# Two of four Chebyshev products made beside the third gather pass of a graph network kernel

## What was changed

The products of the slot rows of terms 0 and 1 become a job "part" beside the third pass; it writes the 292 sums of each slot row to a new DRAM table, `cheb_parts`. The slots stage loads that table and the terms 2 and 3, multiplies only these two (196 columns and 100 columns), and VectorE adds the product to the loaded part in place. So that the job finds PSUM, the pass uses one PSUM buffer instead of two for its own rows (`lanes=1`), and the job has three product banks instead of four. In the slots stage both copies of turned rows are ScalarE's; ScalarE no longer takes the products there.

```diff
-def hop_pass(..., meets=None, jobs=()):
+def hop_pass(..., meets=None, jobs=(), lanes=LINES):
...
-        rows = [ph.psum(f"rows{n}", [P, 1024])[:, 0:C * EDGE] for n in range(LINES)]
+        rows = [ph.psum(f"rows{n}", [P, 1024])[:, 0:C * EDGE] for n in range(lanes)]
...
-                if b >= LINES:
-                    dve.wait_ge(s["copied"], b - LINES + 1)
+                if b >= lanes:
+                    dve.wait_ge(s["copied"], b - lanes + 1)
...
-            pe.wait_ge(s["copied"], batches - 1)
+            pe.wait_ge(s["copied"], batches - (lanes > 1))
...
         if self.narrow:
-            self.product = [ph.psum(..., [P, 4, P]) for n in range(2)]
+            self.product = [ph.psum(..., [P, 4, P if MIX - self.low <= P else 2 * P]) for n in range(2)]
         else:
-            self.product = [ph.psum(..., [P, 512]) for n in range(4)]
+            self.product = [ph.psum(..., [P, 512]) for n in range(self.banks)]
...
-                if q:
-                    pe.wait_ge(self.sem(ph, "taken"), 4 * (q - 1) + c + 1)
-                into = self.product[c][:, 0:MIX]
+                if 4 * q + c >= self.banks:
+                    pe.wait_ge(self.sem(ph, "taken"), 4 * q + c - self.banks + 1)
+                into = self.product[(4 * q + c) % self.banks][:, 0:MIX]
...
-        hop_pass(nc, k, "cheb3", by_dst, StoreHop(nc, k, cheb_c), cheb_b, k.i_cheb, k.w_cheb, k.f_cheb, k.f_cheb[:, 0:1])
-        sources = [(0, x2_slots), (1, cheb_a), (2, cheb_b), (3, cheb_c)]
-        slot_rows(nc, k, "cheb_slots", ChebRows(nc, k, "ends", False, slots, sources, mid_slots, gram=(total, False), turns=2,
-                                                scatter=(by_dst, mid, k.N - 1), copies=("act", "dve", "act", "dve")))
+        hop_pass(nc, k, "cheb3", by_dst, StoreHop(nc, k, cheb_c), cheb_b, k.i_cheb, k.w_cheb, k.f_cheb, k.f_cheb[:, 0:1],
+                 jobs=(ChebRows(nc, k, "part", False, slots, [(0, x2_slots), (1, cheb_a)], parts, part_out=True, banks=3,
+                                copies=("act", "dve")),), lanes=1)
+        sources = [(2, cheb_b), (3, cheb_c)]
+        slot_rows(nc, k, "cheb_slots", ChebRows(nc, k, "ends", False, slots, sources, mid_slots, part_in=parts, gram=(total, False),
+                                                turns=2, scatter=(by_dst, mid, k.N - 1), copies=("act", "act")))
```

More of the change, by code:

```diff
@@ L658, in _, with hop_pass @@
             finish.scalar_end(ph, act)
-def hop_pass(nc, k, name, side, finish, table, index, weight, scale, fix_scale, meets=None, jobs=()):
+def hop_pass(nc, k, name, side, finish, table, index, weight, scale, fix_scale, meets=None, jobs=(), lanes=LINES):
     batches = k.T // EDGE
@@ L679, in hop_pass @@
         fix = ph.sbuf("fix", [P, C])
-        assert batches % LINES == 0
-        rows = [ph.psum(f"rows{n}", [P, 1024])[:, 0:C * EDGE] for n in range(LINES)]
+        assert batches % lanes == 0 and (lanes > 1 or finish.residual is None)
+        rows = [ph.psum(f"rows{n}", [P, 1024])[:, 0:C * EDGE] for n in range(lanes)]
         factors = [ph.psum(f"factors{n}", [P, 512]) for n in range(2)]
@@ L692, in by_channel @@
         def by_channel(b):
-            return rows[b % LINES].rearrange("p (c t) -> p c t", t=EDGE)
+            return rows[b % lanes].rearrange("p (c t) -> p c t", t=EDGE)
         def by_column(b):
-            return rows[b % LINES].rearrange("p (t c) -> p t c", c=C)
+            return rows[b % lanes].rearrange("p (t c) -> p t c", c=C)
         def arrived(eng, b):
@@ L793, in line @@
                     return tile[:, b % LINES, :, :].rearrange("p c t -> p (c t)")
-                nc.vector.tensor_tensor_scan(line(chain), line(keeps), rows[b % LINES], 0.0, ALU.mult, ALU.add)\
+                nc.vector.tensor_tensor_scan(line(chain), line(keeps), rows[b % lanes], 0.0, ALU.mult, ALU.add)\
                   .then_inc(s["chained"], 1)
@@ L1344, in __init__ @@
     def __init__(self, nc, k, tag, dense, batches, sources, out, part_in=None, part_out=False, gram=None, turns=1,
-                 scatter=None, copies=("act",)):
+                 scatter=None, copies=("act",), banks=4):
+        self.banks = banks
         self.sources = [(f"term{power}", table, power) for power, table in sources]
@@ L1377, in buffers @@
         if self.narrow:
-            self.product = [ph.psum(f"{self.tag}_product{n}", [P, 4, P]) for n in range(2)]
+            self.product = [ph.psum(f"{self.tag}_product{n}", [P, 4, P if MIX - self.low <= P else 2 * P]) for n in range(2)]
         else:
-            self.product = [ph.psum(f"{self.tag}_product{n}", [P, 512]) for n in range(4)]
+            self.product = [ph.psum(f"{self.tag}_product{n}", [P, 512]) for n in range(self.banks)]
     def mixed_slot(self, i):
@@ L1516, in scalar @@
                 act.wait_ge(self.sem(ph, "product"), 4 * q + c + 1)
-                nc.scalar.activation(self.mixed[:, m, q % 2 * 4 + c, :], self.product[c][:, 0:MIX], ACT.Copy)\
+                nc.scalar.activation(self.mixed[:, m, q % 2 * 4 + c, :], self.product[(4 * q + c) % self.banks][:, 0:MIX], ACT.Copy)\
                   .then_inc(self.sem(ph, "taken"), 1)
@@ L2498, in graph_layers @@
         hop_sums, mid = table("hop_sums", NP, C), table("mid", NP, WIDE)
-        x3 = table("x3", NP, C)
+        x3, parts = table("x3", NP, C), table("cheb_parts", EP, MIX)
         x1_slots, mid_slots = (table(n, EP, WIDE) for n in ("x1_slots", "mid_slots"))
```

## The program it belongs to

```python
def _cheb(x, prop, w, b):                 # w has K = 2, 3 or 4 matrices
    Tx0 = x
    out = Tx0 @ w[0]
    Tx1 = prop(Tx0)
    out = out + Tx1 @ w[1]
    for k in range(2, K):
        Tx2 = 2.0 * prop(Tx1) - Tx0
        out = out + Tx2 @ w[k]
        Tx0, Tx1 = (Tx1, Tx2)
    return out + b
def prop(h):
    return segment_sum(wn[:, None] * h[row], col, num_segments=n)
feats = [_cheb(x, prop, w2, b2), _cheb(x, prop, w3, b3), _cheb(x, prop, w4, b4)]
concat = concatenate(feats, axis=1)
scale_w = softmax(concat @ attn_w + attn_b, axis=1)
fused = concatenate([feats[i] * scale_w[:, i:i + 1] for i in range(3)], axis=1)
h = fused @ fus_w + fus_b                 # then a batch norm over all nodes and relu
```

## The kernel as it stood

| | us |
|---|---|
| median of 3 runs (15538.91 to 15551.56) | 15549.18 |
| the profiled execution's own time | 15561.93 |
| its span in the profile | 15560.2 |
| PE busy in the span | 4824.7 (31%) |
| DVE busy in the span | 9031.6 (58%) |
| ACT busy in the span | 3569.0 (23%) |
| POOL busy in the span | 8697.2 (56%) |

### Its profile

One profiled execution on the slowest core, in us unless ns is written; L12 is line 12 of the kernel. 1 busy time (PEld: TensorE's weight loads), 2 busy tenths in 40 slices (PEclk: granted clock), 3 DMA queues, 4 the chain that ended last, 5 costly groups with the idle time before them and its releaser, 6 DMA issues. The chain is left out here.

```text
span 15560.2 us, 99573 instructions
## 1 busy us (share of the span) xinstructions
PE 4824.7 (31%) x22709; PEld 3817.8 (25%) x22709; DVE 9031.6 (58%) x14224; ACT 3569.0 (23%) x9205; POOL 8697.2 (56%) x8770
## 2 busy tenths in 40 slices
PE   0000011000000012000153356672299016669766
PEld 0000011000000002000143254552288004447544
DVE  8860445444444445224776796675444876658775
ACT  0000111000000011003523424663132442224431
POOL 0667777777777777773176305776544233310767
PEclk9855555555555555555555556786699556669555
DMA  6200234443334344224654333443243555547653
GB/s 203 105 4 1 74 111 126 115 115 112 112 113 116 112 117 130 55 54 144 220 163 116 100 131 114 127 138 96 89 136 121 177 173 169 169 154 254 215 168 110
DMA packets 953792, 1967.49 MB, mean 126 GB/s; under 512 B 322912, under 2 KB 330957, under 8 KB 949616
## 3 DMA queue, kind: packets, MB, share of 16 engines
q1 hardware_dynamic: 674928, 1585.65, 30.2%
q0 software_dynamic: 278272, 375.46, 10.9%
HBM read 1192.75 MB, written 783.59 MB: 127 GB/s over the span
## 5 line engine op out<-in xcount | busy, mean ns | idle before, releaser
L724 POOL DMA_INDIRECT hop_odd_raw<-hop_table,i_hop x1176 | 1110.2, 944 | 393.2 <-issue 365.3
L724 POOL DMA_INDIRECT hop_even_raw<-hop_table,i_hop x1176 | 1110.1, 944 | 387.7 <-issue 340.9
L520 POOL DMA_INDIRECT cheb_raw<-x,i_near x392 | 445.5, 1136 | 653.5 <-POOLq L89 534.3
L520 POOL DMA_INDIRECT gine_raw<-x,dst_other x392 | 378.1, 964 | 664.4 <-ACT gine_rows L637 525.8
L520 POOL DMA_INDIRECT gine_raw<-conv,i_near x392 | 395.8, 1010 | 610.9 <-POOLq L89 491.7
L1724 POOL DMA_INDIRECT own_raw<-x,i_dst x392 | 388.0, 990 | 602.9 <-POOLq L89 483.7
L1563 PE MATMUL cheb_slots_ends_product<-folded,b_slots_ends_turned_rows 97*128 97x292 f32 (+3 forms) x3136 | 659.6, 353 | 0.0
L981 POOL DMA_INDIRECT mid<-cheb_slots_ends_rows,dst_end x392 | 383.4, 978 | 490.7 <-DVEq L1488 373.7
L1563 PE MATMUL cheb_base_product<-folded,cheb_base_turned_rows 97*128 97x292 f32 x1568 | 563.2, 515 | 178.2 <-ACT cheb_base_mixed L1517 178.2
L748 DVE TENSOR_TENSOR hop_even_rows<-hop_even_raw,hop_even_factors 128x672 f32<-128x672 f32 x168 | 144.9, 862 | 747.8 <-DMA hop_even_raw<-hop_table,i_hop 747.8
L748 DVE TENSOR_TENSOR hop_odd_rows<-hop_odd_raw,hop_odd_factors 128x672 f32<-128x672 f32 x168 | 144.9, 862 | 747.4 <-DMA hop_odd_raw<-hop_table,i_hop 747.4
(11 more groups left out here) (552 smaller groups left out, 22151.2 us busy)
## 6 DMA issues: line engine op xcount, KB each, us to landing
hop_odd_res<-hop_table SPq DMA_DIRECT2D x168, 336.0 KB
hop_table<-hop_odd_sums SPq DMA_DIRECT2D x168, 336.0 KB
hop_even_res<-hop_table SPq DMA_DIRECT2D x168, 336.0 KB
hop_table<-hop_even_sums SPq DMA_DIRECT2D x168, 336.0 KB
start_x_x<-x_and_map SPq DMA_DIRECT2D x98, 400.0 KB, 3.8
x<-start_x_rows SPq DMA_DIRECT2D x98, 400.0 KB
cheb_base_term<-x SPq DMA_DIRECT2D x98, 400.0 KB, 3.7
mid<-cheb_base_rows SPq DMA_DIRECT2D x98, 400.0 KB, 4.6
```

The costliest lines, as they stand in the source:

```text
L520: pool.indirect_dma_start(out=raw_rows[:, b % RAW, g, :], out_offset=None, in_=table, in_offset=bass.IndirectOffsetOnAxis(ap=index[:, t:t ...
L724: pool.indirect_dma_start(out=raw_rows[:, b % RAW, g, :], out_offset=None, in_=table, in_offset=bass.IndirectOffsetOnAxis(ap=index[:, t:t ...
```

## Timing with the edit

The edit saved 1.4% of the run time.

The changed kernel took 15327.18 us (median of 4 runs, 15322.86 to 15342.62) where the kernel before took 15547.05 (4 runs, 15538.91 to 15551.56): ratio 0.9861, 95% interval 0.9847 to 0.9876, or 220 us less.

The account below looks back on a forecast made before the run. TensorE was taken to bound the slots stage, with GpSimd's scatter the next limit, and GpSimd's gathers to pace the third pass. 15549 - 290 + 80 = 15339, rounded to 15340 us; range 15260 to 15450.

Parts of the forecast that it names:

- TensorE's share: Slots stage: of 2466 columns streamed per 128 slot rows, 1424 move to the third pass, 485 us; 1042 stay, 355 us.
- The danger named, half clock in both stages: TensorE near half clock: pass loses 450 us, slots stage saves 130, ending at 15870 us; chance of slower by over 0.2% 0.06.
- The pass: Third pass: taking on the moved products lengthens it from 520 us to about 590 to 620, 80 us lost.
- gathers that slow from 944 to 1136 ns: Third pass: gathers beside a job might slow as in the second pass, 445 + 129 = 574 us.
- a step of 10.5 us: Third pass: each of 56 steps taken as 10.5 us, giving about 590 to 620 us.
- The coupling named: Third pass: VectorE, ScalarE and TensorE wait in program order; a mask copy stands behind the previous step's products; no separate size.
- The slots stage: GpSimd's scatter becomes the next limit, between 500 and 585 us; 550 us taken, so 290 us saved.

## Review

### Why the prediction came out right, and where its terms were off

**The main cause, outright.** The change is faster by 220 us because TensorE was the limit of the slots stage (835 of 840 us busy at full clock) and idle in the gather pass before it. Moving two of four products there took 264 us off the slots stage (851 to 587 us, first product to last scatter) and cost the pass 46 us (523 to 569). With the new slots stage alone, another table loaded in place of the partial sums, the kernel took 269 us less; with the job alone, the old slots stage behind it, 48 us more, by ratio.

**TensorE's share (the prediction had 485 us move and 355 stay, from streamed columns).** Right for the pass: 491 us busy of 513 while it multiplied, at granted clock 0.99. In the slots stage TensorE was 430 us busy of 596 at 0.85, so it is no longer the limit; 430 times 0.85 is some 366 us at full clock, an estimate. The danger named, half clock in both stages, did not come: in the pass the engine was kept at work with hardly a gap and got the full clock.

**The pass (80 us lost predicted, 46 measured).** Two errors in one term. First, the prediction allowed for gathers that slow from 944 to 1136 ns, as in the second pass, which also has a job beside it: they took 944 ns, also at 255 GB/s of DMA traffic. What slows the second pass's gathers is not any job but the mix in its job, five wide VectorE operations a batch with two SBUF inputs each: of 344 gather issues there, the 191 that did not meet it took 0.94 us, and all 125 long ones (1.06 to 1.73 us) started while one of its operations ran. The job beside the third pass has no such operation, only copies and products out of PSUM. Second, a step of 10.5 us: a full step with two halves took 10.07, and the mean of all was 9.59. The coupling named, masks on ScalarE behind the products, is real (110 us of waits of the scan) but costs only 19 us of the pass: issuing the masks a step ahead shortened it from 569 to 549 us. With one of the job's two terms left out the pass took 522 us, its old length; with one PSUM buffer and no job, 523 us.

**The slots stage (290 us saved predicted, 264 measured).** That GpSimd's scatter would be the next limit was right, and 550 us was too low for the 587 measured. The missing piece is why an issue takes 0.97 us at one time and up to 1.75 at another. It is not the DMA traffic: with the partial sums' loads cut to an eighth nothing changed (ratio 0.9860 beside 0.9861, mean issue 1141 ns in both). It is VectorE's mix: of 310 issues, 103 were long and all 103 started while one of its five wide operations with two SBUF inputs ran. With the scores and weighted products in PSUM, none of 392 issues passed 1017 ns, though 145 of 251 in a window met the mix. The stage then took 563.5 us. The Trainium skill ("SBUF — State Buffer", section "SBUF: two separate sides") says that VectorE and GpSimd share a pair of SBUF ports as an exclusive lock, that a VectorE operation with two SBUF inputs takes it only against a GpSimd operation that reads SBUF, and that whichever starts first keeps it. The traces agree in part: such operations lengthen issues that start while they run, ones with an input in PSUM don't, and 40 issues that had started before the first operation of a mix stayed at 0.97 us. But the cost fell on GpSimd alone: VectorE's wide operations kept 0.95 to 0.96 us and began no later beside an issue. The same section (its part "Who interferes with whom") adds that a `tensor_tensor` was not seen to stall DMAs issued by GpSimd; for the indirect ones here, whose row numbers lie in SBUF, the measurement says otherwise. No run shows which step of an issue waits.

**The second limit.** Not in the prediction at all: the slots stage's loads come late. With only one of eight columns scattered the stage still took 504 us from first to last product, and with one of eight columns of the partial sums loaded as well 386. With six buffers instead of four, loads four batches ahead, the mix through PSUM and the masks a step ahead, the kernel took 0.9804 of the time before, with the slots stage at 521.6 us; 392 issues at 1.27 us are 498, and the first starts 22 us into the stage. The stage is then at its scatter floor.

So the mechanism was right, and the forecast of 15340 us came so close to 15327 by luck: its two mis-sized terms, 34 us too much lost and 26 us too much saved, nearly cancel.

### What to carry to other kernels

A stage whose one engine is full can be relieved into a neighbour that leaves that engine idle, and the sum has two sides to be read from rows: the next limit in the relieved stage, and the room in the neighbour up to its own limit. Once a GpSimd-issued scatter or gather becomes the limit, look at what VectorE does beside it, since here an issue that started while a wide operation with two SBUF inputs ran took 0.1 to 0.8 us longer, and one operand in PSUM avoided that. The bank must not be taken from something that needs it: with TensorE left one buffer for turned rows the kernel lost 54 us. Before blaming traffic for late loads, give the loads more buffers: here 240 GB/s became 282.

### What the runs showed of the hardware that was not expected

- One scatter issue of 128 rows took 0.97 us beside PSUM-reading VectorE operations and 1.08 to 1.75 us (84 of 103 over 1.4) when it started while one with two SBUF inputs ran; the mean was 1141 ns at 142 GB/s of DMA traffic as at 217. Gather issues of 0.94 us became 1.06 to 1.73 us in the same way.
- The cost was one-sided: the VectorE operations kept their 0.95 to 0.96 us, and an issue already under way when the first of them began kept its 0.97 us.
- Gather issues took 944 ns with 76 GB/s of traffic in the pass and with 255.
- TensorE, 491 us busy of 513 in the pass, was granted 0.99 of its clock there; with one of the two terms left out (305 of 450 us busy) it was granted 0.83.
